# Reordered score, value and token-product work in a vision-tower kernel, with its loops written out

## What was changed

- The `Fori` loops of the batch stage on all five engines become Python loops, so each round has its own instructions.
- TensorE does the four score tiles of a batch in a row. The first x turn of the next batch comes after them and ahead of `route`.
- The fourth token product is split in two halves of 12 matmuls. Value tiles 0 and 1 stand behind the first half, value tiles 2 and 3 behind the second; the turns of probabilities 2 and 3 and of attention tile 0 lie between. The projections 1 and 2 move one turn ahead.
- ScalarE and VectorE follow that order; on VectorE the tie sum, the group maximum and the pick of routing move into the next round, between its x tiles, and the first norm stands ahead of `odds` 3 and `turned` 1. GpSimd makes the power behind two scalings in place of one.

```diff
--- before.py
+++ after.py
@@ -310,7 +310,7 @@
             sp.dma_start(bias_tab[96:128, 3, :], bass.AP(tab_scratch.tensor, 2 * 32 * 256, [[256, 32], [1, 256]])).then_inc(tab_spread, 16)
             sp.wait_ge(bd_zeroed, 2)
             spread_kv(0, WIDE0, 4, True)
-            with sp.Fori(0, 2) as b:
+            for b in range(2):
                 j01, j2, j3, jw = jobs_in(b)
                 load_x(b + 2, PREP[1] + j01)
                 spread_kv(b + 1, jw + 1, j3 + 8, False)
@@ -390,6 +390,21 @@
                 s = t % 2
                 products(bank[i][:, 0:C], [(xT_high[:, s, k, :], xT_low[:, s, k, :], w_tok_high[:, k, :], w_tok_low[:, k, :])
                                            for k in range(8)]).then_inc(filled[i], 1)
+
+            def token_product_half(t, base, j2, j3, part):
+                i, j = (2, j2) if t % 2 == 0 else (3, j3)
+                s = t % 2
+                if part == 0:
+                    pe.wait_ge(copied[0], base[0] + t + 1)
+                    pe.wait_ge(copied[1], base[1] + t + 1)
+                    room(i, j + t // 2)
+                passes = [(xT_high, w_tok_high, k) for k in range(8)] + [(xT_high, w_tok_low, k) for k in range(8)] + \
+                         [(xT_low, w_tok_high, k) for k in range(8)]
+                for n in range(12 * part, 12 * part + 12):
+                    lhs, rhs, k = passes[n]
+                    last = nc.tensor.matmul(bank[i][:, 0:C], lhs[:, s, k, :], rhs[:, k, :], start=(n == 0), stop=(n == 23))
+                if part == 1:
+                    last.then_inc(filled[i], 1)
 
             def turn_xn(b, j01, ready, rows=xn, first=0):
                 pe.wait_ge(ready, 4 * (b + 1))
@@ -511,14 +526,14 @@
                 wide(r, 4, WIDE0)
             for t in range(TILES):
                 value_rows(t, 2, 2)
-            scores(0, WIDE0 + 1, (0, 1, 2))
-            with pe.Fori(0, 3) as b:
+            scores(0, WIDE0 + 1, range(TILES))
+            for b in range(3):
 
                 j01, j2, j3, jw = jobs_in(b)
                 ja, j2a, j3a = j01 + 4, j2 + 2, j3 + 2
                 x_jobs = after(PREP, j01)
-                turn_x(b + 1, 0, x_jobs)
-                scores(b, jw - 1, (3,))
+                if b == 0:
+                    turn_x(1, 0, x_jobs)
                 turn_x(b + 1, 1, x_jobs)
                 token_products(0, x_jobs, j2, j3)
                 turn_x(b + 1, 2, x_jobs)
@@ -527,22 +542,23 @@
                 token_products(2, x_jobs, j2, j3)
                 turn_probs(b, 0, ja)
                 turn_probs(b, 1, ja)
-                token_products(3, x_jobs, j2, j3)
+                token_product_half(3, x_jobs, j2, j3, 0)
                 values(b, 0, ja, jw)
+                values(b, 1, ja, jw)
                 turn_probs(b, 2, ja)
-                values(b, 1, ja, jw)
                 turn_probs(b, 3, ja)
                 turn_att(b, 0, j2a)
+                token_product_half(3, x_jobs, j2, j3, 1)
                 values(b, 2, ja, jw)
+                values(b, 3, ja, jw)
                 out_proj(0, j2a, j3a)
                 turn_att(b, 1, j2a)
-                values(b, 3, ja, jw)
                 turn_xn(b + 1, ja + 2, xn_ready)
+                out_proj(1, j2a, j3a)
                 turn_att(b, 2, j2a)
-                out_proj(1, j2a, j3a)
                 wide(2, ja + 2, jw + 1)
+                out_proj(2, j2a, j3a)
                 turn_att(b, 3, j2a)
-                out_proj(2, j2a, j3a)
                 wide(3, ja + 2, jw + 1)
                 out_proj(3, j2a, j3a)
                 wide(0, ja + 2, jw + 1)
@@ -550,10 +566,10 @@
                 for t in range(TILES):
                     value_rows(t, j2 + 6, j3 + 6)
                 turn_xn(b, ja + 3, xn2_ready)
-                scores(b + 1, jw + 2, (0, 1,))
+                scores(b + 1, jw + 2, range(TILES))
+                if b < 2:
+                    turn_x(b + 2, 0, after(PREP, ja + 4))
                 route(b, ja + 3, j2 + 8)
-                scores(b + 1, jw + 2, (2,))
-            scores(3, LW - 1, (3,))
             turn_probs(3, 0, L01)
             turn_probs(3, 1, L01)
             values(3, 0, L01, LW)
@@ -784,28 +800,28 @@
             act.wait_ge(q_consts, 3)
             queries(0, WIDE0)
             queries(1, WIDE0)
-            with act.Fori(0, 3) as b:
+            for b in range(3):
                 j01, j2, j3, jw = jobs_in(b)
                 ja = j01 + 4
                 x_jobs = after(PREP, j01)
                 take_x(0, x_jobs, j2, j3)
+                exps(b, 0)
+                exps(b, 1)
                 take_x(1, x_jobs, j2, j3)
-                exps(b, 0)
                 keep_h(b + 1, 0)
                 take_x(2, x_jobs, j2, j3)
-                exps(b, 1)
+                exps(b, 2)
                 keep_h(b + 1, 1)
                 take_x(3, x_jobs, j2, j3)
-                exps(b, 2)
+                exps(b, 3)
                 probs(0, ja, jw)
                 keep_h(b + 1, 2)
-                exps(b, 3)
                 probs(1, ja, jw)
+                evens(0, jw)
+                evens(1, jw)
+                probs(2, ja, jw)
+                probs(3, ja, jw)
                 keep_h(b + 1, 3)
-                evens(0, jw)
-                probs(2, ja, jw)
-                evens(1, jw)
-                probs(3, ja, jw)
                 evens(2, jw)
                 evens(3, jw)
                 take_xn(ja + 2)
@@ -1041,33 +1057,38 @@
                 value_rows(t, 2, 2)
             dve.wait_ge(tab_spread, 96)
             row_maxima(0, 0, WIDE0 + 1)
-            with dve.Fori(0, 3) as b:
+            row_maxima(0, 1, WIDE0 + 1)
+            for b in range(3):
                 j01, j2, j3, jw = jobs_in(b)
                 n, j2a, j3a = high_in(b), j2 + 2, j3 + 2
                 take_x(0, after(HIGH0, n))
+                if b:
+                    route_ties(j2 - 1)
+                    route_max(j2 - 1)
                 take_x(1, after(HIGH0, n))
-                row_maxima(b, 1, jw - 1)
+                if b:
+                    route_pick(b - 1)
+                row_maxima(b, 2, jw - 1)
                 h_stats(b + 1, 0, j2, j3)
                 take_x(2, after(HIGH0, n))
-                row_maxima(b, 2, jw - 1)
+                row_maxima(b, 3, jw - 1)
+                row_sums(b, 0)
                 h_stats(b + 1, 1, j2, j3)
                 take_x(3, after(HIGH0, n))
-                row_maxima(b, 3, jw - 1)
-                row_sums(b, 0)
-                h_stats(b + 1, 2, j2, j3)
                 row_sums(b, 1)
                 row_sums(b, 2)
-                h_stats(b + 1, 3, j2, j3)
+                h_stats(b + 1, 2, j2, j3)
                 odds(b, 0)
-                first_variance(b + 1, j2, j3)
                 row_sums(b, 3)
                 odds(b, 1)
+                h_stats(b + 1, 3, j2, j3)
+                first_variance(b + 1, j2, j3)
                 turned(0, j2a, j3a)
+                odds(b, 2)
                 first_norm(b + 1)
-                odds(b, 2)
+                odds(b, 3)
                 turned(1, j2a, j3a)
                 residual(b, 0, j3a)
-                odds(b, 3)
                 take_xn(n + 4)
                 turned(2, j2a, j3a)
                 residual(b, 1, j3a)
@@ -1083,12 +1104,14 @@
                 value_rows(3, j2 + 6, j3 + 6)
                 take_xn(n + 5)
                 row_maxima(b + 1, 0, jw + 2)
-                route_ties(j2 + 8)
-                route_max(j2 + 8)
-                route_pick(b)
+                row_maxima(b + 1, 1, jw + 2)
+            row_maxima(3, 2, LW - 1)
+            route_ties(L2 - 1)
+            row_maxima(3, 3, LW - 1)
+            row_sums(3, 0)
+            route_max(L2 - 1)
+            route_pick(2)
             for t in range(1, TILES):
-                row_maxima(3, t, LW - 1)
-            for t in range(TILES):
                 row_sums(3, t)
                 if t == 2:
                     odds(3, 0)
@@ -1214,14 +1237,15 @@
             pool.wait_ge(vec_loaded, 80)
             pool.wait_ge(xn_ready, TILES)
             add_bias(0)
-            with pool.Fori(0, 3) as b:
+            for b in range(3):
                 j01, j2, j3, jw = jobs_in(b)
                 for t in range(TILES):
                     shift(b, t)
                 scale(b, 0, jw)
+                scale(b, 1, jw)
                 power(b + 1, eps_added, var_eps, rstd, rstd_ready)
-                for t in range(1, TILES):
-                    scale(b, t, jw)
+                scale(b, 2, jw)
+                scale(b, 3, jw)
                 add_bias(b + 1)
                 power(b, eps2_added, var_eps2, rstd2, rstd2_ready)
             for t in range(TILES):
```

## The computation

```python
h = einsum('bhid,oi,od->bho', x, weighted_sum, weight)      # 4 x 512 x 256

n = layernorm(h)
q, k, v = split(n @ qkv_w.T + qkv_b)                        # q * 16 ** -0.5
attn = softmax(q . k[13 neighbours] + rpb)
h = h + (attn . v[13 neighbours]) @ proj_w.T + proj_b

n = layernorm(h)                                            # groups of 32 tokens
logits = einsum('bgtd,des->bgtes', n, controller) + tie     # 128 experts
perm = (logits == max(logits over the 32 tokens))
inner = relu(einsum(n, perm, f1) + bias)
h = h + einsum(inner @ f2, perm)
```

## Baseline

| | before |
|---|---|
| median of 3 runs | 279.62 us (279.11 to 281.07) |
| the profiled execution: time, span | 280.02 us, 278.2 us |
| TensorE matmul busy | 247.2 us (89%) |
| TensorE weight load busy | 209.1 us (75%) |
| VectorE busy | 184.3 us (66%) |
| ScalarE busy | 124.0 us (45%) |
| GpSimd busy | 63.5 us (23%) |
| 94.7 to 135.0 us (one round of the loop): TensorE busy | 39.32 of 40.30 us |
| 175.0 to 215.0 us (behind the loop): TensorE busy | 31.79 of 40.00 us |

### Profiler output for the unedited kernel

The page is one execution under the profiler, slowest core; times in us unless marked ns, Lnnn a source line. Parts: engine busy times, 40 slices in busy tenths (PEclk is TensorE's granted clock), DMA queues, the critical chain, the costliest instruction groups (busy, mean ns, idle before and its releaser), DMA issues.

```text
span 278.2 us, 7906 instructions
## 1 busy us (share of the span) xinstructions
PE 247.2 (89%) x3113; PEld 209.1 (75%) x3113; DVE 184.3 (66%) x416; ACT 124.0 (45%) x226; POOL 63.5 (23%) x81
## 2 busy tenths in 40 slices
PE   3897389999999999999999999949778969989995
PEld 3897269998788899778799778737556769986663
DVE  4556134677937767955787865785979826666664
ACT  2541323455346354516435434544257925554331
POOL 8602300213620131531112441152232100000000
PEclk9999569999999999999999999968999999999999
DMA  6803635692023882004830803660999900001222
GB/s 205 303 7 104 210 131 136 135 265 78 2 48 103 131 247 75 0 2 99 166 35 0 297 5 75 154 75 4 179 194 189 333 16 5 2 2 58 78 79 93
DMA packets 35863, 30.07 MB, mean 108 GB/s; under 512 B 21216, under 2 KB 31744, under 8 KB 35840
## 3 DMA queue, kind: packets, MB, share of 16 engines
q1 hardware_dynamic: 35840, 29.74, 42.7%
HBM read 23.34 MB, written 4.33 MB: 99 GB/s over the span
## 4 chain that ended last, share of the span: by engine, by line
PE 72%; SPq 10%; DVE 9%; issue 5%; ACT 2%; POOL 1%; DMA 1%; DVEq 0%; ACTq 0%
PE bank L366 26%; PE bank L356 17%; PE bank L442 6%; PE bank L638 5%; PE bank L424 5%; SPq L291 4%; PE bank L670 3%; PE bank L455 3%; PE bank L619 3%; DVE xn L898 2%; DVE xnT_low L873 2%; DVE perm_bd L1115 1%; PE bank L587 1%; PE bank L588 1%; SPq L302 1%
## 5 line engine op out<-in xcount | busy, mean ns | idle before, releaser
L1197 POOL TENSOR_TENSOR score<-score,row_max 128x512 f32<-128x512 f32 x16 | 16.8, 1049 | 77.0 <-DVE row_max L927 77.0
L873 DVE TENSOR_TENSOR xT_low<-bank,xT_high 128x512 fp32r<-128x512 f32 x32 | 20.6, 686 | 14.9 <-ACT xT_high L710 14.9
L710 ACT CAST xT_high<-bank 128x512 fp32r<-128x512 f32 x32 | 17.5, 593 | 16.2 <-PE bank L356 16.1
L838 ACT COPY dispT<-bank 128x512 f32 (+1 forms) x32 | 16.9, 590 | 9.7 <-PE bank L588 9.7
L442 PE MATMUL bank<-v_bd,probT 128*32 128x128 f32 x512 | 18.3, 286 | 1.5 <-issue 1.5
L455 PE MATMUL bank<-w_proj,attT 128*128 128x256 f32 x64 | 16.8, 385 | 1.0 <-DVE h L953 1.0
L356 PE MATMUL bank<-ident,x_sb 128*128 128x128 f32 x128 | 17.5, 277 | 0.0
L442 PEld LDWEIGHTS bank<-v_bd,probT 128*32 128x32 f32 x512 | 13.8, 114 | 4.7 <-issue 4.2
L731 ACT COPY h<-bank 128x256 f32<-128x256 f32 x16 | 6.0, 373 | 25.0 <-DVE stat L883 25.0
L1156 DVE COPY mixed<-bank 128x512 f32<-128x512 f32 x16 | 11.1, 692 | 8.3 <-PE bank L356 8.3
L1204 POOL TENSOR_TENSOR att<-att,row_inv 128x256 f32<-128x256 f32 x16 | 9.9, 621 | 28.9 <-DVE att L937 28.9
(11 more groups left out here) (131 smaller groups left out, 609.7 us busy)
## 6 DMA issues: line engine op xcount, KB each, us to landing
x_sb<-x SPq DMA_DIRECT2D x16, 512.0 KB, 4.8
f_sb<-L_ffn_f SPq DMA_DIRECT2D x16, 256.0 KB, 10.4
v_bd<-v_scratch SPq DMA_DIRECT2D x16, 240.0 KB, 4.0
k_bd<-kT SPq DMA_DIRECT2D x16, 128.0 KB, 2.4
v_scratch<-v_sb SPq DMA_DIRECT2D x4, 512.0 KB, 3.2
f_early<-L_ffn_f SPq DMA_DIRECT2D x4, 512.0 KB, 5.5
f_late<-L_ffn_f SPq DMA_DIRECT2D x4, 512.0 KB, 7.0
out<-y_sb SPq DMA_DIRECT2D x16, 128.0 KB, 1.7
```

What stands on the lines that cost most here:

```text
L710: nc.scalar.copy(dst, bank[i][:, :]).then_inc(high_done[i] if done is None else done, 1)
L838: nc.scalar.copy(dispT[:, half, :, groups], bank[k].rearrange("p (c e) -> p e c", c=4)).then_inc(copied[k], 1)
L873: nc.vector.tensor_tensor(dst, bank[i][:, :], high_part.bitcast(F32), ALU.subtract).then_inc(copied[i], 1)
L1197: nc.gpsimd.tensor_tensor(rows, rows, row_max[:, t, :].unsqueeze(2).broadcast_to([P, 16, KEYS]), ALU.subtract).then_inc(shifted, 1)
```

## Measured

The edit cost 1.4% of the run time.

| | before | changed |
|---|---|---|
| median of 4 runs | 280.0 us (279.11 to 281.07) | 285.0 us (283.3 to 287.66) |
| ratio, 95% interval | 1 | 1.0136 (1.009 to 1.0181) |
| the profiled execution: time, span | 280.02 us, 278.2 us | 283.9 us, 282.0 us |
| TensorE matmul busy | 247.2 us (89%) | 248.5 us (88%) |
| VectorE busy | 184.3 us (66%) | 183.0 us (65%) |

Ratios here leave out executions that stood apart from the others of their kernel in the slower direction, as the one of 287.66 us did. 1.0136 on the 279.62 us given above for the kernel before is 283.4 us, so the kernel became slower. The two profiled spans differ by 3.8 us, and that is what is taken apart here.

A forecast was written before the change was run, and what follows sets the result against it. TensorE was taken as the bound through the loop's three batches. 279.6 - 3.2 (joins) + 5.0 (norm wait and low parts) + 0.3 (last batch) = 281.7, said as 281.2 us for a sooner DVE drain; range 276.5 to 284.0 us.

The forecast's parts named there:

- this wait: First norm chain behind the fourth token product: 4.6 us needed, about 3.3 covered, so TensorE waits 1.3 us a batch.
- one wait a round before the change: Loop before the change: TensorE busy nearly all the time, one 0.66 us wait a batch ahead of the wide key products.
- the gain of the joins: Score and value tiles joined on TensorE: 0.21 us saved per join plus tiling changes, about 1.1 us a batch, 3.2 in three.
- the two joins of scores: Score tiles in a row on TensorE: two joins a batch, part of the gain of about 1.1 us.
- the two joins of values: Value tiles in pairs on TensorE: two joins a batch, part of the gain of about 1.1 us.
- the break in the halved product: Fourth token product in halves: one extra break a batch, already taken off the gain of about 1.1 us.
- the low parts of `xn`: Second projection's copy stands behind the normalisation and delays these low parts by about 0.35 us a batch.
- Half a microsecond without a source: End of the sum: DVE queue may drain a little sooner, so 281.2 us was said in place of 281.7.
- The last batch: No gain there from earlier scores, its first value tile having begun when the value spread had landed; about 0.3 us lost.
- Writing out the loops: Batch loops as straight code: removes no TensorE wait that the prediction could see.

## Review

### Why the kernel became slower, and where the prediction failed

**The main cause.** In each of three rounds the first norm of the next batch comes 1.11 us late for TensorE, 3.3 us in all, where the whole kernel lost 3.8. The change splits the fourth token product around value tiles 0 and 1, and moves that tile's statistics behind `odds` 1 on VectorE. From the statistics to the end of the norm it takes 4.3 us over VectorE, ScalarE and GpSimd (113.43 to 117.75), and only 3.4 us of TensorE work stand behind the second half. Putting the product in one piece on TensorE alone did not help (283.15 us, the same 1.11 us wait), since the statistics were still late on VectorE. Putting it whole and the chain back to its early place on all engines took the wait away and 1.40 us from each round: 279.15 us, a ratio of 0.9973, against 285.13 us and 1.0143 for the change beside it. The halves with nothing else of the chain moved were not run; that they too would suffice is read from the statistics, for which VectorE waited 1.47 us on the second half.

The prediction had this wait right in place and nearly in size. It put the halves as the reason, estimated a chain of 4.6 us against 3.3 us of cover, and so forecast 1.3 us a round. That the statistics moved on VectorE as well, and that this alone would keep the wait, it did not say. It also counted one wait a round before the change, of 0.66 us; the trace has a second, of 0.3 us ahead of the second norm's turn, which stayed (0.25 us) and so costs the sum nothing.

**Direction and size.** The forecast was 281.2 us, slower by 0.6%, with a chance of 0.50 for a change within 1% and 0.32 for slower by over 1%, which is what came. The measured ratio of 1.0136 is 283.4 us on 279.62, inside the range to 284.0; the plain median of 285.0 is outside. The size was missed by over half: 1.6 us forecast, 3.8 us measured.

**The step that failed: the gain of the joins.** The prediction summed 1.1 us a round, from the row of 64 small matmuls that takes 1.95 us against two of 1.08 and an estimated 0.1 for each change of tiling saved. About 0.6 of it stood for the two joins of scores, and the scores, routing and x turns did give 0.55. The rest, some 0.5, stood for the two joins of values less the break in the halved product. Those gave 0.10: without the wait, and without the 0.20 us that x tile 3 costs (below), the stretch from the turn of probabilities 0 to the turn of `xn` is 10.46 us in place of 10.56. So the gain was 0.65 us in place of 1.1. With the product whole and the norm early the same stretch, again less 0.2, is 10.2 us, which makes the pairs alone worth 0.4: the split takes back most of what they save. In the first of the three rounds the joined scores gained nothing that lasted: the first token product began at 51.77 us in place of 51.81, as TensorE waited 1.05 us for VectorE's low part of an x tile.

**A term that did not come.** The prediction added 0.35 us a round for the low parts of `xn`, behind the second projection's copy. The stretch from the turn of `xn` to the wide product became 0.08 us shorter.

**A term that it did not have.** VectorE is later with its part of x tile 3. In its new order a row sum of the softmax stands ahead of the second tile's statistics, beside the row maximum that stood there before. On these statistics waits ScalarE's kept copy, behind it stands ScalarE's high part of x tile 3, and VectorE's low part waits for that. Here is the changed kernel's timeline:

```profile
102.42 0.69 DVE L943 TENSOR_REDUCE row_max<-score 128x16 f32<-128x512 f32 x1
...
103.03 0.68 DVE L947 TENSOR_REDUCE row_sum<-score 128x16 f32<-128x512 f32 x1
...
103.91 0.37 DVE L899 BATCH_NORM_STATS2 stat<-bank 128x6 f32<-128x256 f32 x1
...
104.58 1.08 ACT L726 CAST xT_high<-bank 128x512 fp32r<-128x512 f32 x2
...
105.20 1.29 DVE L889 TENSOR_TENSOR xT_low<-bank,xT_high 128x512 fp32r<-128x512 f32 x2 [0.93 <-ACT xT_high L726]
```

The low part ends at 106.49, while TensorE turns the probabilities into the same banks from 106.04 on. In the kernel before it ended at 104.85, ahead of that turn at 105.61. The turn now begins 0.11 us later in the round and takes 0.99 us from its start to the next product's in place of 0.79: 0.3 us in all. With scores, routing and softmax put back in their old order, and the halved product and value pairs kept, both were as before (10.43 and 0.79 us), though that kernel took 287.9 us through another wait, of 1.44 us a round.

In sum a round lost 0.67 us, where the prediction's terms came to 0.55. That they are so close is luck: a gain that was 0.45 too large and a loss of 0.3 left out stand against a wait that was 0.2 too large and a term of 0.35 that did not come.

**Half a microsecond without a source.** The terms summed to 281.7 us, and 0.5 was taken off since VectorE's queue might drain sooner. No run shows that. VectorE was busy for 183.0 us in place of 184.3, and behind the rounds the kernel lost 1.6 us.

**The last batch.** The prediction said that earlier scores would bring nothing there, since the first value tile waits for the values' copy from memory, and put a loss of 0.3 us on it. The first half is right. The turn of probabilities 1 came at 182.65 in place of 183.37, though everything ahead of it ran 2.2 us later, but the first value tile waited until 188.54. It waits on the copy of the values back from memory. The last piece was issued from 183.67 to 184.73, and such pieces take 4.1 us from issue to landing in the median. With the idle time filled, that issue ended 1.50 us later and the tile began 1.04 us later. That the wait is this one is read from these numbers; no run moved the copy on purpose. The loss was 1.0 us: 0.32 us up to the first value tile, which I put down to that copy, and 0.69 us from there to the third, in the clock. TensorE's one wait became longer, 5.24 us in place of two of 2.98 and 1.51 us with a turn between. The granted clock fell from 1.00 to 0.50, which is the lower of its two levels, 1.2 GHz of 2.4, and stayed there for both of the first value tiles (1.94 us each, 1.08 at the full clock). Before, it had fallen too, but the second tile took only 1.24 us. Keeping the engine at work with 44 unread transposes held the clock at 1.00 and brought the third tile to 3.70 us behind the first, against 5.58. The kernel took 281.64 us with them, a gain that the intervals do not resolve. The Trainium skill, on the page "TensorE: Matmul & The Clock Gate", section "What's actually happening", says that the array is throttled by default and activity releases the throttle; the trace agrees, with 0.50 granted behind the idle stretch and 1.00 once the tiles have run.

**Writing out the loops** was forecast to remove nothing, and did not: alone it took 280.03 us, a ratio of 1.0007. The Trainium skill, on the page "Runtime: NRT & Kernel Launch", section "Instruction fetch mechanics", says that a taken branch can cost a fetch stall, a reason to unroll. A round written out took 43.20 us against 43.37 with the loop, so at most 0.17 us a round of it is seen here.

**The rest.** Some 0.6 us of the 3.8 lie behind those value tiles, 0.5 of it in the expert products (25.76 us from the first one to the first turn behind them before, 26.26 changed). TensorE stops there at places that no engine ends: 1.15 and 0.48 us before, 1.44 and 0.41 us changed. The kernel with its loops alone written out has 3.7 us of such stops in its profiled execution, of 281.24 us, and another execution of the changed kernel has one, of 1.54 us. They differ between executions of one kernel and between kernels; what sets them was not tried.

### What to carry to other kernels

When an instruction is moved, follow what hangs behind its result over all engines, and compare that chain with the work left behind it on the bound engine: here 4.3 us of chain against 3.4 us of cover made the wait of 1.11 us a round, for a value pairing worth 0.4 us at best. Undo such a move on every engine that took part in it; undone on one alone it looked innocent. Where the bound engine has to wait in any case, work that is pulled ahead of the wait only makes the wait longer, and the clock may fall further in it, as here.

### What the runs showed of the hardware that was not expected

- A tile of 32 small matmuls after an idle stretch took 1.94 us at the lower clock against 1.08 us, and a 5.24 us wait cost 1.9 us in the first two tiles, beyond its own length.
- Joining such tiles saved little: a row of 128 took 3.70 us, against 1.95 for 64 and 1.08 for 32. What stands between them counts as much: eight transposes hold TensorE 1.02 us from start to start behind such a tile, and 0.79 us behind a token product (both in the kernel before).
- In the straight code of the expert products TensorE stops for 0.4 to 1.9 us at places that no engine ends, 1.6 us in all in the kernel before and 3.7 us with its loops written out. The cause stays open.
